# Causal attention on one core: products of probabilities by values in two bursts per group instead of three

## The edit

Key tile 1 moves from the stop after unit 5 to one after unit 3, where key tile 0 joins it from the stop after unit 2. Key tile 3 moves from the stop after unit 5 to the one after unit 8, ahead of key tile 2.

```diff
-WEIGH_AT = {2: (0,), 5: (1, 3), 8: (2,)}
+WEIGH_AT = {3: (0, 1), 8: (3, 2)}
```

## The program it belongs to

```python
def _causal_attn(q, k, v):
    scale = 1.0 / math.sqrt(q.shape[-1])
    scores = jnp.einsum('bthd,bshd->bhts', q, k) * scale
    t = q.shape[1]
    mask = jnp.tril(jnp.ones((t, t), dtype=bool))
    scores = jnp.where(mask, scores, -jnp.inf)
    attn = jax.nn.softmax(scores, axis=-1)
    return jnp.einsum('bhts,bshd->bthd', attn, v)
...
ctx = _causal_attn(q, k, v)
...                              # q2 = convolution of ctx along the tokens
ctx2 = _causal_attn(q2, k, v)
out = ctx2.reshape(b, s, d) @ out_w.T + out_b
```

## The kernel as it stood

| | before |
|---|---|
| median of three runs | 1542.68 us (1538.69 to 1552.23) |
| profiled execution, own time | 1540.06 us |
| its span | 1538.5 us |
| TensorE matmul busy | 1367.0 us (89%) |
| VectorE busy | 1018.8 us (66%) |
| ScalarE busy | 765.4 us (50%) |
| mean granted TensorE clock | 0.93 |
| L811, VectorE maxima | 640 of 676 ns |
| L785, ScalarE exponentials | 640 of 598 ns |
| L919, probabilities by values | 2048 of 447 ns |
| 260 to 360 us, inside the first attention | PE 97.89, DVE 89.39, ACT 72.35 us busy; clock 1.00 |

### Its profile

The page is one execution under the profiler, slowest core; times in us unless marked ns, Lnnn a source line. Parts: engine busy times, 40 slices in busy tenths (PEclk is TensorE's granted clock), DMA queues, the critical chain, the costliest instruction groups (busy, mean ns, idle before and its releaser), DMA issues. The chain is left out here.

```text
span 1538.5 us, 31611 instructions
## 1 busy us (share of the span) xinstructions
PE 1367.0 (89%) x10532; PEld 1010.5 (66%) x10532; DVE 1018.8 (66%) x2091; ACT 765.4 (50%) x1267; POOL 198.0 (13%) x224
## 2 busy tenths in 40 slices
PE   5969999999688999999927689999799999699998
PEld 4756556656476656656526568888577777478886
DVE  5747888888224888888639656566665666544544
ACT  2323777777321577777703345555353444245554
POOL 4100000000121000000046320010221221300000
PEclk9985999999898799999968789999899999789999
DMA  8994767765376567776442000000000000000000
GB/s 285 375 382 124 166 160 158 165 159 140 129 291 224 124 163 157 167 162 158 138 150 98 23 18 1 1 0 1 4 0 1 1 0 1 1 14 15 27 28 28
DMA packets 103077, 163.06 MB, mean 106 GB/s; under 512 B 10784, under 2 KB 53408, under 8 KB 101728
## 3 DMA queue, kind: packets, MB, share of 16 engines
q1 hardware_dynamic: 102112, 161.28, 37.2%
q0 software_dynamic: 896, 0.92, 0.3%
HBM read 94.01 MB, written 67.63 MB: 105 GB/s over the span
## 5 line engine op out<-in xcount | busy, mean ns | idle before, releaser
L811 DVE TENSOR_REDUCE block_max<-bank 128x4 f32<-128x512 f32 x640 | 404.5, 676 | 60.5 <-PE bank L870 58.3
L785 ACT ACTIVATE attn_probs<-bank 128x512 f32<-128x512 f32 x640 | 347.0, 598 | 192.4 <-PE bank L870 190.8
L877 PE MATMUL bank<-k,q 48*128 48x512 f32 (+3 forms) x1024 | 313.0, 403 | 27.2 <-PEq L278 12.4
L890 PE MATMUL bank<-q,k 49*128 49x512 f32 (+3 forms) x1024 | 299.1, 372 | 2.3 <-issue 0.9
L1278 ACT ACTIVATE spare<-bank,ffn_bias_e,ffn_share 128x512 f32<-128x512 f32 x256 | 198.9, 779 | 189.4 <-PE bank L1372 164.2
L1372 PE MATMUL bank<-xt_sb,ffn_w 128*128 128x512 f32 (+1 forms) x1024 | 286.9, 403 | 6.4 <-POOL rounded L1256 6.4
L1316 DVE TENSOR_TENSOR spare<-spare 128x512 f32<-128x512 f32 x224 | 154.2, 691 | 175.0 <-ACT spare L1278 175.0
L890 PEld LDWEIGHTS bank<-q,k 49*128 49x128 f32 x1024 | 165.5, 193 | 98.1 <-ACT attn_probs L785 87.9
L1372 PEld LDWEIGHTS bank<-xt_sb,ffn_w 128*128 128x128 f32 x1024 | 194.8, 192 | 51.5 <-POOL rounded L1256 6.6
L877 PEld LDWEIGHTS bank<-k,q 48*128 48x128 f32 x1024 | 171.7, 199 | 49.9 <-DVE block_max L811 29.8
L870 PE MATMUL bank<-later,pick 64*128 64x128 bf16 (+2 forms) x1280 | 204.1, 244 | 0.0
(11 more groups left out here) (147 smaller groups left out, 1619.1 us busy)
## 6 DMA issues: line engine op xcount, KB each, us to landing
k<-k_parts SPq DMA_DIRECT2D x128, 192.0 KB, 3.6
q<-q_parts SPq DMA_DIRECT2D x128, 192.0 KB, 4.3
attn_v<-v_ones SPq DMA_DIRECT2D x64, 256.0 KB, 3.8
weighed<-attn_raw SPq DMA_DIRECT2D x64, 256.0 KB, 2.0
q_parts<-qkv_out_parts SPq DMA_DIRECT2D x16, 512.0 KB, 5.9
k_parts<-qkv_out_parts SPq DMA_DIRECT2D x16, 512.0 KB, 5.4
v_ones<-qkv_v SPq DMA_DIRECT2D x8, 1024.0 KB, 7.6
spare<-weighed SPq DMA_DIRECT2D x32, 256.0 KB
```

Source lines behind the costliest of these rows:

```text
L785: act.activation(probs[r % 2][:, u, :], exp_bank[exp_bank_of(r, u)][:, :], ACT.Exp, scale=SCALE).then_inc(s_exp_read, 1)
L811: dve.tensor_reduce(out, blocks, AX.X, ALU.max).then_inc(s_max_read, 1)
L877: pe.matmul(max_bank[bank_of(u)][:, c:c + w], q[r][at:at + ROWS, h, qt * P:(qt + 1) * P], k[r][at:at + ROWS, h, 0:w], start=(c == 0), stop ...
L890: pe.matmul(exp_bank[exp_bank_of(r, u)][:, c:c + w], k[r][at:at + ROWS + 1, h, kt * P:(kt + 1) * P], q[r][at:at + ROWS + 1, h, kt * P:S], ...
```

## Measured

Change in run time: +5.8%.

| | before | after |
|---|---|---|
| median (runs) | 1543.36 us (4) | 1634.8 us (4), 1628.19 to 1640.59 |
| ratio, 95% interval | | 1.0583, 1.0552 to 1.0613: slower |
| profiled execution, span | 1538.5 us | 1639.0 us |
| mean granted TensorE clock | 0.93 | 0.907 |

A forecast was written before the change was run, and what follows sets the result against it. The prediction took TensorE as nearly full but tied to VectorE in a loop: 0.7 us of new wait less 0.14 saved, about 0.55 us a group, +33 us over some 60 groups, giving 1575 us (1552 to 1591, 8 in 10).

The forecast's parts named there:

- Unit 3 must wait about 0.7 us for VectorE, and nothing repays it: Ahead of unit 3, which takes unit 0's bank: TensorE idles from 261.41 to about 262.15, 0.7 us, never regained later.
- The bursts cost 1.64 and 0.79 us, one entry and exit less: Bursts of 896 and 384 columns: 2.43 us together against 2.57 for the three before, saving 0.14 us a group.
- The balance is 0.55 us a group, 33 us: Each group with units two groups ahead: 0.7 lost less 0.14 saved, about 0.55 us; +33 us over some 60 groups.
- The strongest way to the other side, that unit 3 hardly waits: 1534 us: Ahead of unit 3: only the saved burst entry counts, 0.14 x 62 = 9 us less, 1534 us; held unlikely.

## Afterwards

### Why the prediction missed: the direction held, the size did not

The kernel went from 1543.36 to 1634.8 us. **The main cause is a hole in TensorE's work ahead of unit 3.** Each of a group's ten score units waits until VectorE has read the unit before it in its bank. With the first burst behind unit 3 instead of unit 2, that unit wants the bank of unit 0 while VectorE still has shifts, transposes and the read of unit 0 to do. The hole costs twice: of the 91 us, some 48 are the wait in the loop of TensorE and VectorE, and 37 are TensorE's granted clock, which falls to 0.50 behind it in about every second group. The last 6 us do not hang on the hole. With the hole filled by matmuls of no use the kernel took 1597.74 us, which parts the two. With the hole taken away, by reading unit 0 ahead of the shifts, it took 1549.94 us with both bursts of the change.

- *Unit 3 must wait about 0.7 us for VectorE, and nothing repays it.* Right. The trace has a stretch of 0.70 us with 0.19 us of work ahead of unit 3, of which 0.50 to 0.52 us stand as a wait for VectorE. Unit 3 starts 1.70 us after the end of the wait ahead of unit 1 (289.49 to 291.19), where the burst started 1.03 us after it before: 0.67 us lost. The read of unit 9 still waits for unit 9 (0.49 us).
- *The bursts cost 1.64 and 0.79 us, one entry and exit less.* Right at the full clock: 1.64 us (313.23 to 314.87) and 0.79 us (287.13 to 287.92). The saving of 0.14 us a group is there and is outweighed. At the halved clock the long burst took 3.00 us.
- *The balance is 0.55 us a group, 33 us.* Mis-sized, and the first step that failed: undisturbed groups take 9.06 us instead of 8.25, 0.81 more, 45 us over 56 groups. With the hole filled and the clock up the kernel still took 1597.74 us, above the range of 1552 to 1591 us, so this term and the 6 us of the next item were enough to leave it. The prediction let unit 3 go by at its usual pace behind the wait. From the end of the wait ahead of unit 1 to the burst it was 1.03 us before (309.86 to 310.89) and is 2.36 us (289.49 to 291.85): 1.33 more. From the long burst to the next one, the units take 2.70 us (284.43 to 287.13) instead of 3.09: 0.39 less. 1.33 - 0.39 - 0.14 is 0.80. Moving unit 3 out of the stream saved 0.39 us there; begun anew behind the wait it took 0.66.
- *Every fourth group.* This step was missing too, for 6 us. There VectorE also takes a reciprocal of 0.55 us ahead of the read of unit 5. As the traces read, a burst between units 5 and 6 covered it before; with units 4 to 8 in a row such a group takes 0.53 us more (9.60 against 9.06). It does not come from the hole: with unit 0 read ahead of the shifts it is there as well (8.77 against 8.24).
- *The clock.* This step was missing, and it is the larger part of the miss: the sum priced every burst at the full clock of 1.00 that the trace of before shows. 28 of the long bursts, besides the first of each attention, took some 3 us instead of 1.71, 39 us together; with the hole filled, 37 us came back. The Trainium skill, TensorE: Matmul & The Clock Gate, section "A second HAM failure mode: psum-queue depth-cycling", tells of a kernel in which short idle spells between groups of matmuls, as it cycled through its banks, made the clock swing between half and full. This trace agrees: 0.50 in 302.80 to 304.30, right behind the hole, and 1.00 from 305.80.
- *The strongest way to the other side, that unit 3 hardly waits: 1534 us.* It did not come. What it would have been worth is seen where unit 0 was read ahead of the shifts: even without the wait the two bursts brought nothing, 1.0041 (1.0022 to 1.006) of before, although its usual group took 8.24 us against 8.25. Its 6 us over before are the twelve groups with the reciprocal.

Two rivals fell. That a burst of 896 columns is too long, so that VectorE runs dry, does not hold: the same burst one unit earlier gave 1556.54 us, and three bursts of the old lengths with the first behind unit 3 gave 1645.55 us. That the clock follows the length of the burst does not hold either: it stayed up through 60 long bursts with the hole filled, and fell with bursts no longer than before.

Open: why the clock falls in one group and not in the next, with the same hole. That the reciprocal makes every fourth group longer was read from the traces and not tested by a run.

### What to carry to other kernels

A burst of matmuls between two uses of a small ring of banks also gives the reading engine its time; before it is moved, look at which read ends just ahead of the next unit in that bank. Here that margin was 0.3 us, and the read stood behind 1.07 us of other work of VectorE. Where a move opens a hole in a TensorE that was full, price the clock too: besides some 48 us of wait, the clock behind the hole cost 37 us. A burst also covers what the reading engine does only now and then, here a reciprocal in every fourth group. And a cure besides moving the burst back is to put the read that frees the bank ahead of the work that nobody waits for yet: that gave 1549.94 us, and the burst one unit earlier 1556.54.

### What the hardware showed that was not expected

The granted clock fell from 1.00 to 0.50 behind about every second of the holes of 0.70 us with 0.19 us of work in them, one in each group; over 160 to 260 us TensorE was still busy for 93.10 us of 100, and the clock was 0.93 there. Holes of 0.19 us, one a group, left it at 1.00 in the kernel before (97.35 us of 100 busy). And work of no use made the kernel faster: two more matmuls a group, 1634.8 to 1597.74 us.
